# Graph kernel: stores of node sums issued by SyncE, semaphores cleared by ranges, and a chunk's sums and state side by side for two products

### Which function is being tuned?

```python
h = relu(layernorm(x)); out = h = relu(h @ lin0_w.T + lin0_b)
eh = relu(e_feat @ en1_w.T + en1_b)
w_e = (eh @ en2_w.T + en2_b).reshape(-1, D, D)          # D = 32
for _ in range(6):
    msg = einsum('ei,eio->eo', out[src], w_e)
    m = relu(segment_sum(msg, dst, n_nodes) + conv_bias)
    gi, gh = m @ wih.T + bih, h @ whh.T + bhh
    ir, iz, inn = split(gi, 3); hr, hz, hn = split(gh, 3)
    r, z = sigmoid(ir + hr), sigmoid(iz + hz)
    n = tanh(inn + r * hn)
    out = h = (1 - z) * n + z * h
```

### Which lines change?

ScalarE still copies a group's sums to `cp` (`sums_out`), but SyncE waits for the copy, reads the window's first node and issues the store. SyncE issues the features of a group one step further ahead in its own list. The update of a chunk starts one step earlier, and its sums are loaded a step before that. In kind 1 the load goes to a buffer `c_xh` in which VectorE puts the state `h` beside the sums, two node columns at a time; each of the two transposes then holds sums and state of two columns, and each of two products of 512 columns uses a joint weight matrix `bd_xh`. `close` clears neighbouring semaphores by one instruction for a range. The loop gets a hint for its back edge. The diff, cut:

```diff
         def close(sems, gathers=()):
-            for s in gathers:
-                nc.gpsimd.dma_reset(range(s.num, s.num + 1))
-                nc.gpsimd.sem_clear(s)
-            for s in sems:
-                nc.gpsimd.sem_clear(s)
+            for nums in neighbours(gathers):
+                nc.gpsimd.dma_reset(nums)
+            for nums in neighbours((*gathers, *sems)):
+                nc.gpsimd.sem_clear(nums)
             nc.all_engine_barrier()
...
             def start_step(c):
-                return sums_for(c) + lag + 2
+                return sums_for(c) + lag + 1
...
+                    def store(g):
+                        b, n = g % 2, g // 2
+                        sp.wait_ge(e_cp, g + 1)
+                        wait(sp, e_st[1 - b], (n + b) * 16)
+                        first_node = sp.value_load(gbase_i[0:1, g:g + 1], min_val=0, max_val=N)
+                        sp.dma_start(table[bass.ds(first_node, WIN), :], cp[:, b, 0:DW]).then_inc(e_st[b], 16)
+
+                    features(0, 0)
                     for s in range(last_step + 1):
-                        if s < G:
-                            features(s, s % 2)
-                        c = chunk_at(s, 0)
+                        if s + 1 < G:
+                            features(s + 1, (s + 1) % 2)
+                        if 0 <= s - lag < G:
+                            store(s - lag)
+                        c = chunk_at(s, -1)
...
                     def node_stage1(s):
+                        c = chunk_at(s, -1)
+                        if c is not None:
+                            wait(dve, n_tr, c - 1)
+                            dve.tensor_copy(c_xh[:, c % 2, :, 1, :],
+                                            in_chunk(hcur, c).rearrange("p (q b) d -> p q (b d)", b=2)).then_inc(n_pre, 1)
...
                         if kind == 1:
-                            pe.matmul(ps[3][0:P, 0:8 * D], lhsT=tp[:, i % 4, 0, :], rhs=bd_ih[:, 0:8 * D],
-                                      start=True, stop=False)
-                            pe.matmul(ps[3][0:P, 0:8 * D], lhsT=tp[:, i % 4, 1, :], rhs=bd_hh[:, 0:8 * D],
-                                      start=False, stop=True)
-                            pe.matmul(ps[3][0:P, 8 * D:12 * D], lhsT=tp[:, i % 4, 0, :], rhs=bd_ih[:, 8 * D:12 * D],
-                                      start=True, stop=True)
-                            pe.matmul(ps[3][0:P, 12 * D:16 * D], lhsT=tp[:, i % 4, 1, :], rhs=bd_hh[:, 8 * D:12 * D],
-                                      start=True, stop=True).then_inc(n_mm, 1)
+                            for q in range(2):
+                                last = pe.matmul(ps[3][0:P, 8 * D * q:8 * D * q + 8 * D], lhsT=tp[:, i % 4, q, :],
+                                                 rhs=bd_xh[:, :, :].rearrange("p b c -> p (b c)"), start=True, stop=True)
+                            last.then_inc(n_mm, 1)
...
-                    def store(g):
+                    def sums_out(g):
                         b, n = g % 2, g // 2
                         wait(act, e_st[b], n * 16)
                         act.wait_ge(e_ch, g + 1)
...
-                        act.wait_ge(e_cp, g + 1)
-                        wait(act, e_st[1 - b], (n + b) * 16)
-                        first_node = act.value_load(gbase_i[0:1, g:g + 1], min_val=0, max_val=N)
-                        act.dma_start(table[bass.ds(first_node, WIN), :], cp[:, b, 0:DW]).then_inc(e_st[b], 16)
...
-            with nc.Fori(0, STEPS // 2) as _pair:
+            with nc.Fori(0, STEPS // 2, hint_back_edge=True) as _pair:
                 dense_sweep(1, feat2, feat)
                 dense_sweep(1, feat, feat2)
```

More of the change, by code:

```diff
@@ L121, in wait, with neighbours @@
                 eng.wait_ge(s, v)
-        def close(sems, gathers=()):
-            for s in gathers:
-                nc.gpsimd.dma_reset(range(s.num, s.num + 1))
-                nc.gpsimd.sem_clear(s)
-            for s in sems:
-                nc.gpsimd.sem_clear(s)
+        def neighbours(sems):
+            ranges = []
+            for n in sorted({s.num for s in sems}):
+                if ranges and ranges[-1].stop == n:
+                    ranges[-1] = range(ranges[-1].start, n + 1)
+                else:
+                    ranges.append(range(n, n + 1))
+            return ranges
+        def close(sems, gathers=()):
+            for nums in neighbours(gathers):
+                nc.gpsimd.dma_reset(nums)
+            for nums in neighbours((*gathers, *sems)):
+                nc.gpsimd.sem_clear(nums)
             nc.all_engine_barrier()
@@ L956, in bass_gnn @@
         c_agg = sb("c_agg", [P, 2, CB, D])
+        c_xh = sb("c_xh", [P, 2, 2, 2, 2 * D])
+        bd_xh = sb("bd_xh", [128, 2, 4 * D])
         c_rz = sb("c_rz", [P, 2, CB, 2 * D])
@@ L1033, in _ @@
                                 wait(sp, n_pre, c - 1)
-                            sp.dma_start(c_sum[:, c % 2, :, :] if kind == 0 else c_agg[:, c % 2, :, :],
-                                         table[CN * c:CN * c + CN, :].rearrange("(p b) d -> p b d", p=P)
-                                         ).then_inc(n_ld[c % 2], 16)
+                            if kind == 1:
+                                sp.dma_start(c_xh[:, c % 2, :, 0, :],
+                                             table[CN * c:CN * c + CN, :].rearrange("(p q b) d -> p q (b d)", p=P, b=2)
+                                             ).then_inc(n_ld[c % 2], 16)
+                            else:
+                                sp.dma_start(c_sum[:, c % 2, :, :] if kind == 0 else c_agg[:, c % 2, :, :],
+                                             table[CN * c:CN * c + CN, :].rearrange("(p b) d -> p b d", p=P)
+                                             ).then_inc(n_ld[c % 2], 16)
                         c = chunk_at(s, store_at)
@@ L1045, in _ @@
                                              in_chunk(hcur, c).rearrange("p b d -> p (b d)")).then_inc(n_fs, 16)
+                    for b in range(2):
+                        sp.wait_ge(e_st[b], 16 * len(range(b, G, 2)))
                     sp.wait_ge(n_fs, 16 * NCH)
@@ L1169, in node_stage1 @@
                             dve.wait_ge(n_mm, c + 1)
-                            dve.tensor_tensor(c_rz[:, b, :, :], ps[3][0:P, 0:8 * D].rearrange("p (b c) -> p b c", c=2 * D),
+                            products = ps[3][0:P, 0:16 * D].rearrange("p (b c) -> p b c", c=4 * D)
+                            dve.tensor_tensor(c_rz[:, b, :, :], products[:, :, 0:2 * D],
                                               bias_ih[:, None, 0:2 * D].to_broadcast([P, CB, 2 * D]), ALU.add)
-                            dve.tensor_tensor(c_in[:, b, :, :], ps[3][0:P, 8 * D:12 * D].rearrange("p (b d) -> p b d", d=D),
+                            dve.tensor_tensor(c_in[:, b, :, :], products[:, :, 2 * D:3 * D],
                                               bias_ih[:, None, 2 * D:3 * D].to_broadcast([P, CB, D]), ALU.add)
-                            dve.tensor_tensor(c_hn[:, b, :, :], ps[3][0:P, 12 * D:16 * D].rearrange("p (b d) -> p b d", d=D),
+                            dve.tensor_tensor(c_hn[:, b, :, :], products[:, :, 3 * D:4 * D],
                                               bias_hh[:, None, 2 * D:3 * D].to_broadcast([P, CB, D]), ALU.add
@@ L1319, in turn @@
                             pe.wait_ge(n_ld[c % 2], 16 * (c // 2 + 1))
[L1320 to L1323, removed]
+                            pe.wait_ge(n_pre, c + 1)
+                            for q in range(2):
+                                last = pe.transpose(ps[5][:, 128 + 128 * q:128 + 128 * q + P],
+                                                    c_xh[:, c % 2, q, :, :].rearrange("p x bd -> p (x bd)"), ident[0:P, 0:P])
+                            last.then_inc(n_tr, 1)
                         else:
@@ L1436, in turned_out @@
                         if kind == 1:
-                            act.activation(tp[:, i % 4, 0, :], ps[5][:, 128:128 + P], ACT.Relu, bias=bias_conv[:, 0:1])
-                            act.activation(tp[:, i % 4, 1, :], ps[5][:, 256:256 + P], ACT.Copy).then_inc(n_tc, 1)
+                            turned = ps[5][:, 128:384].rearrange("p (q n) -> p q n", n=128)
+                            act.activation(tp[0:2 * D, i % 4, 0:2, :], turned[0:2 * D, :, 0:P], ACT.Relu,
+                                           bias=bias_conv[0:2 * D, 0:1])
+                            act.activation(tp[2 * D:4 * D, i % 4, 0:2, :], turned[2 * D:4 * D, :, 0:P], ACT.Copy
+                                           ).then_inc(n_tc, 1)
                         elif k == 0:
@@ L1493, in _ @@
                         if 0 <= s - lag < G:
-                            store(s - lag)
+                            sums_out(s - lag)
                         node_functions(s)
-                    for b in range(2):
-                        act.wait_ge(e_st[b], 16 * len(range(b, G, 2)))
-                        if kind == 0:
```

(8 more changed lines are left out.)

### Where does the old version spend its time?

The page is one execution under the profiler, slowest core; times in us unless marked ns, Lnnn a source line. Parts: engine busy times, 40 slices in busy tenths (PEclk is TensorE's granted clock), DMA queues, the critical chain, the costliest instruction groups (busy, mean ns, idle before and its releaser), DMA issues. The chain is left out here.

```text
span 18567.1 us, 294201 instructions
## 1 busy us (share of the span) xinstructions
PE 13405.4 (72%) x105838; PEld 9640.0 (52%) x105838; DVE 7313.2 (39%) x14618; ACT 6222.9 (34%) x17806; POOL 13283.8 (72%) x14083
## 2 busy tenths in 40 slices
PE   5777788887888788888888788878888433333333
PEld 4666555555555555555555555555555333333333
DVE  2111255554555455544555455545555322211111
ACT  0111244444444444444444444444444100000000
POOL 5777777767777677767777677767777577777777
PEclk9999999998999899999999899989999655555555
DMA  2222222222222222222222222222222111111111
GB/s 74 82 83 83 73 67 69 66 65 64 67 68 69 61 68 66 68 62 69 67 68 68 60 68 68 68 62 68 68 68 66 40 29 30 30 24 16 17 16 16
DMA packets 926403, 1085.32 MB, mean 58 GB/s; under 512 B 457883, under 2 KB 773734, under 8 KB 924966
## 3 DMA queue, kind: packets, MB, share of 16 engines
q1 hardware_dynamic: 248742, 708.56, 11.8%
q0 software_dynamic: 450144, 231.37, 8.3%
q10 hardware_dynamic: 226080, 126.30, 2.2%
HBM read 919.56 MB, written 145.58 MB: 57 GB/s over the span
## 5 line engine op out<-in xcount | busy, mean ns | idle before, releaser
L1054 POOL DMA_INDIRECT xg<-feat,src_idx x12504 | 11805.9, 944 | 4633.1 <-issue 3922.9
L1244 PE MATMUL bank<-xm,ehg 128*128 128x384 f32 x18756 | 7122.8, 536 | 1935.6 <-DVE xm L1085 1610.4
L1085 DVE SCALAR_TENSOR_TENSOR xm<-bank,rank_t,xg 128x384 f32<-128x384 f32 x9378 | 5484.8, 613 | 3228.6 <-PE bank L1244 2657.1
L1244 PEld LDWEIGHTS bank<-xm,ehg 128*128 128x128 f32 x18756 | 3800.2, 209 | 4773.4 <-DVE onehot L1078 1358.0
L1421 ACT ACTIVATE gb<-bank 128x384 f32<-128x384 f32 x9378 | 4503.6, 491 | 3605.8 <-PE bank L1244 3591.4
L1303 PE MATMUL bank<-xg,gb 128*128 128x32 f32 x6252 | 1390.6, 401 | 2536.6 <-DVE xg L1112 1287.7
L1303 PEld LDWEIGHTS bank<-xg,gb 128*128 128x128 f32 x6252 | 1357.5, 331 | 2583.6 <-issue 2578.6
L1054 POOL DMA_INDIRECT gb<-feat,src_idx x1563 | 1475.4, 944 | 564.2 <-issue 475.8
L1262 PE MATMUL bank<-gb,w 128*32 128x120 f32 x60288 | 1740.5, 268 | 0.0
L1429 ACT ACTIVATE sx<-bank 32x36 f32<-32x36 f32 (+1 forms) x3768 | 704.2, 187 | 2510.6 <-PE bank L1273 2469.5
L1392 ACT ACTIVATE cp<-bank 128x32 f32<-128x32 f32 (+1 forms) x471 | 93.4, 198 | 4300.8 <-PE bank L1310 4300.8
(11 more groups left out here) (176 smaller groups left out, 5627.0 us busy)
## 6 DMA issues: line engine op xcount, KB each, us to landing
ehg<-ehid SPq DMA_DIRECT2D x942, 640.0 KB
xg<-feat,src_idx POOLq DMA_INDIRECT x12504
ehid<-ehg ACTq DMA_DIRECT2D x157, 640.0 KB, 3.1
eft<-in_ef_t SPq DMA_DIRECT2D x157, 160.0 KB, 2.8
ehg<-in_ef_e SPq DMA_DIRECT2D x157, 160.0 KB
gb<-feat,src_idx POOLq DMA_INDIRECT x1563
nodesum<-cp ACTq DMA_DIRECT2D x1256, 16.0 KB
feat<-hcur SPq DMA_DIRECT2D x200, 62.5 KB
```

What stands on the lines that cost most here:

```text
L1054: pool.indirect_dma_start(out=xe[:, g % 4, j, 0:D], out_offset=None, in_=feat_in[:, :], in_offset=bass.IndirectOffsetOnAxis(ap=src_idx[:, ...
L1085: dve.scalar_tensor_tensor(xm[:, t % 4, :].rearrange("p (i w) -> p i w", w=W), ps[7][:, None, 0:W].to_broadcast([128, D, W]), rank_t[:, t: ...
L1244: pe.matmul(ps[t % 3][:, 0:D * W], lhsT=ehg[:, b, KF * j:KF * j + KF], rhs=xm[:, t % 4, :], start=True, stop=True).then_inc(e_pt, 1)
```

### What were the times without the change?

| what | value |
|---|---|
| time, median of 3 runs | 18569.25 us (18566.98 to 18575.14) |
| profiled execution | 18569.07 us, span 18567.1 us |
| GpSimd busy | 13283.8 us (72%) |
| TensorE busy | 13405.4 us (72%) |
| VectorE busy | 7313.2 us (39%) |
| ScalarE busy | 6222.9 us (34%) |
| gathers into `xg` (L1054) | x12504, 944 ns each, 11805.9 us busy; idle before them 4633.1 us, of it 3922.9 us issue |
| load of hidden features `ehg<-ehid` (SyncE) | x942, 640.0 KB each |
| store `nodesum<-cp` (ScalarE) | x1256, 16.0 KB each |

### Faster or slower?

Faster: a run takes 2.4% less time than it did.

The kernel after takes 18126.65 us (median of four runs, 18123.04 to 18127.98), before 18572.19 us in the same comparison: a ratio of 0.9761, 95% interval [0.9749, 0.9773]. That is 445.5 us less.

The account below looks back on a forecast made before the run. GpSimd's gathers were to bound the message sweeps once TensorE's steps shortened. Stalls 270, sweep-end lag 155 and boundaries 35 us summed to 460, of which 440 were counted on: 18130 us, range 18010 to 18330.

Parts of the forecast that it names:

- GpSimd's gathers set the pace once TensorE keeps up: In the six message sweeps, gathers at 1.26 us each set the pace; 270 of 321.4 us of GpSimd stalls go.
- What the move takes off TensorE's steps: Per chunk about 4.5 us: 0.55 per ordinary step, 0.5 in the products' step, 1.1 each before sigmoid and tanh.
- A chunk takes TensorE 78.5 us, and about 74.5 with the change, under GpSimd's 78: In message sweeps, TensorE's time per chunk of 6.25 steps drops from 78.5 to about 74.5 us, below GpSimd's 78.
- Two products cost 0.4 us more than four: In a chunk's products on TensorE, two of 512 columns stream 1024 where four streamed 768, some 0.4 us back.
- TensorE's lag at a sweep's end falls from 38 to 12 us, worth 155: From last gather to last group's outer products, 38 us falls to about 12: 6 x 26, about 155 us.
- Fewer clears and the hint give 35 us: At sweep boundaries, some 3 us at each of nine ends and 8 more, about 35 us.
- SyncE's load of features, now behind a store, could hold TensorE up: Counter-case: 1 us wait in each of 942 steps, 0.45 net, gives about 18990 us; slower was given 0.05.

### Why was the prediction right, and where its steps were off?

The main cause: the store of node sums left ScalarE's list of steps, where it held up the next evacuation, sigmoid or tanh by 1.1 us. With only the store put back on ScalarE the kernel took 18542.11 us, 23 us under the kernel before; with only the store moved it took 18170.22 us, 395.5 under; with the whole change 18126.65, 445.5 under (each against the kernel before in the same comparison). The forecast was 18130 us, faster, in a range of 18010 to 18330.

- *GpSimd's gathers set the pace once TensorE keeps up.* Right. A message sweep's gathers took 2000 us before and 1952 after, 1563 times 1.25 us (the 0.31 us that the forecast put between two gathers held some of the pauses; it is 0.30). GpSimd's waits for TensorE of up to 4.0 us, 321.4 in all, became 25.0 us of ordinary gaps. The stalls were put at 270 us; the sweeps shrank by 285.0.
- *What the move takes off TensorE's steps.* Right in kind, wrong in size. An ordinary step was to fall by 0.55 us and fell by 0.8 to 1.2, from 10.7 to 11.2 us to 9.9 or 10.3. TensorE's waits for ScalarE's evacuations, 325.1 us in 459 times, shrank to 3.0 us in 17. The sigmoid's and the tanh's step were to fall by 1.1 us each, and fell by 1.5 and 2.1, as TensorE also ran at its lower clock for a shorter time after the shorter wait (mean granted clock of these steps 0.79 before, 0.88 after). The step of a chunk's products was to fall by 0.5 and didn't: it took 12.39 us before and with the store's move alone.
- *A chunk takes TensorE 78.5 us, and about 74.5 with the change, under GpSimd's 78.* The conclusion held, but the sum is wrong and its end was luck. The forecast's own steps (3.25 of 11.1, then 12.4, 16.1 and 16.6) add up to 81.2 us, and less the 4.1 that it took off they would stay at 77.1, barely under GpSimd's pace. The steps after add up to about 73.7 (those that don't wait for gathers). The start was 2.7 us too low and the saving 3.4 too small.
- *Two products cost 0.4 us more than four.* Wrong, also in sign. The prediction, and the account of the change ahead of it, gave each product 512 columns. It has 256: the profile names four matmuls of 128x256 for the two products, so 512 columns stand against 768. The product step fell from 12.4 to 11.95 us, and with four products put back it is 12.39. As GpSimd sets the pace, that gained nothing: with four products the whole kernel took 18111.31 us, 15 less, within the runs' uncertainty.
- *TensorE's lag at a sweep's end falls from 38 to 12 us, worth 155.* The lag fell further, to 8.8 us, worth 6 x 29.4 = 176 us. What the step left out is the work behind it: from the last group's outer products to the last update of state it took 34.4 us instead of 25.8, about 52 us over six ends. The six pauses together shrank by 147.8 us, clears and hint included, where lag, clears and hint at those ends had been put at about 180.
- *Fewer clears and the hint give 35 us.* Right: with one clear for each semaphore again and no hint the kernel took 33.6 us more. GpSimd cleared from 8351.2 to 8354.4 us at one sweep end before, in 46 instructions on one line alone; after, three ranges take 0.4 us at the same place.
- *SyncE's load of features, now behind a store, could hold TensorE up.* It didn't. Where the store is issued at 7800.23 the load follows at 7800.63, and TensorE's outer products for that group begin at 7813.07; the list of TensorE's waits has no such load.

The forecast came out within 4 us partly by luck. Its terms summed to 460 us, and it counted on 440 without saying what the other 20 stood for. Stalls and lag gave some 36 us more than their terms, and the longer work at a sweep's end, which it left out, took about 52 back; these nearly offset each other.

The Trainium skill ("Trainium Kernel Development and Optimization", Key Constraints) states that DMAs issued by SyncE, ScalarE and GpSimd share the same 16 DMA engines, and that issuing from several of them at once saves only the sequencer's issue time. The trace agrees: 23.4 MB went from one queue (126.30 to 102.90 MB) to the other (708.56 to 731.96), the total stayed at 1085 MB, and the gain is ScalarE's 1.1 us per step.

Why the work at a sweep's end got longer is known in part. From the last group's outer products to the last copy of sums it took 17.6 to 20.0 us in every kernel with the store on SyncE, also with a chunk's update one step later or with four products, against 12.9 before and 14.7 with the store back on ScalarE. TensorE waits twice at each end for a load of sums where it waited once (65.8 us in 12 waits, before 35.8 in 6); that is 30 of the 52 us. Of these 30, 19.4 are the six new waits: the sums had landed, but the load was held 8.6 to 9.0 us in SyncE's list behind a store that waits for ScalarE's copy. Before, with no store in that list, such a load left at 8314.87, right after the landing, and TensorE came to it only 13.5 us later. No run put the load ahead of that store, so what this would give back is not shown. The other wait grew from 6.0 to 7.7 us an end. It is as long (45.9 us in six) with the store back on ScalarE and the joint layout kept, and shorter (41 us) with four products, which points to the load in two pieces. The remaining 22 us stay open; TensorE's clock was at 0.82 in the 20 us that follow 8097, where before it was at 1.00 in the 13.5 us that answer to them.

### What carries over to other kernels?

Issuing a transfer from an engine with tight steps costs what its list waits for and loads ahead of the issue, here 1.1 us at each of 942 group steps. Whether removing it pays is read from the stages that pace the kernel: ScalarE was busy 34% of the span, yet its list delayed TensorE, and through the ring of buffers GpSimd. Once the next engine sets the pace, shorter steps of the others gain nothing (0.44 us less in each step of a chunk's products gained no time here), and the drain at the end of a stage is to be counted anew, as loads that a lag had hidden come onto the path. A store put into another engine's list also holds up what stands behind it there: here a load of sums, for 8.6 to 9.0 us at each sweep's end.

### What did the runs show that had not been expected?

- A wait of TensorE cost more than its length: 1.1 us less waiting made the tanh's step 2.1 us shorter, as the outer products behind it took 8.10 us instead of 9.10. In the sigmoid's step it was 1.2 us less waiting for 1.5.
- The load of the same sums took 0.89 us to issue in SyncE's queue into the split layout and 0.31 into the whole one, and 3.3 against 2.1 us until TensorE could start on it.
- With the lag down from 38 to 9 us, the work behind the last group's outer products got longer: loads of sums that TensorE's late work had hidden came onto the path (waits of 65.8 us, 12 times, against 35.8, 6 times), and TensorE's clock fell to a mean of 0.82 in the 20 us around the first of them.
